# Score products of a causal attention: 128 instead of 256 columns for the half tiles

## The diff under test

In `scores` the first query tile is multiplied by the first key tile alone, and in `scores_t` the second key tile by the second query tile alone: two of the four products of each call have 128 columns instead of 256. The other two products, the masks, all readers and all waits are as they were.

```diff
                     for qt in range(2):
                         c0 = b * S + qt * P
-                        pe.matmul(SB[:, a, qt * S:(qt + 1) * S], qst[rs, hp, c0:c0 + P], kst[rs, hp, bs(b)],
+                        pe.matmul(SB[:, a, qt * S:qt * S + (qt + 1) * P], qst[rs, hp, c0:c0 + P],
+                                  kst[rs, hp, b * S:b * S + (qt + 1) * P],
                                   start=(qt == 0), stop=False, skip_group_check=True)
...
                     for half in range(2):
                         c0 = b * S + (1 - half) * P
-                        pe.matmul(TB[:, a, half * S:(half + 1) * S], kst[rs, hp, c0:c0 + P], qst[rs, hp, bs(b)],
+                        q0 = (1 - half) * P
+                        pe.matmul(TB[:, a, half * S + q0:(half + 1) * S], kst[rs, hp, c0:c0 + P],
+                                  qst[rs, hp, b * S + q0:(b + 1) * S],
                                   start=(half == 0), stop=False, skip_group_check=True)
```

## The program it belongs to

```python
Q = split_heads(Xn @ Wq + bq)
K = split_heads(Xn @ Wk + bk)
V = split_heads(Xn @ Wv + bv)
scores = jnp.einsum('bhqd,bhkd->bhqk', Q, K) / jnp.sqrt(jnp.float32(D_HEAD))
causal = jnp.tril(jnp.ones((n_ctx, n_ctx), dtype=bool))
scores = jnp.where(causal, scores, jnp.float32(-jnp.inf))
A = jax.nn.softmax(scores, axis=-1)
AV = jnp.einsum('bhqk,bhkd->bhqd', A, V)
```

## Baseline

| | before |
|---|---|
| time, median of 3 runs | 442.58 us (440.75 to 443.15) |
| span of the profiled execution | 439.9 us |
| PE busy | 367.2 us (83%) |
| DVE busy | 238.6 us (54%) |
| POOL busy | 231.9 us (53%) |
| ACT busy | 163.7 us (37%) |

### Its profile

One profiled execution on the slowest core, in us unless ns is written; L12 is line 12 of the kernel. 1 busy time (PEld: TensorE's weight loads), 2 busy tenths in 40 slices (PEclk: granted clock), 3 DMA queues, 4 the chain that ended last, 5 costly groups with the idle time before them and its releaser, 6 DMA issues.

```text
span 439.9 us, 7408 instructions
## 1 busy us (share of the span) xinstructions
PE 367.2 (83%) x2807; PEld 291.1 (66%) x2807; DVE 238.6 (54%) x500; ACT 163.7 (37%) x296; POOL 231.9 (53%) x210
## 2 busy tenths in 40 slices
PE   0281875789999989844796899899999999999996
PEld 0171654457877777843584678688888888888884
DVE  4771669674558866696868333235334234234235
ACT  2220732267856647612242322223232232232231
POOL 2441336977668886682664022565654654654530
PEclk9998898899999975855899599999999999999999
DMA  8300000007000000000740044190909063410002
GB/s 251 104 1 0 0 1 0 3 3 208 14 4 4 4 4 1 3 2 6 229 130 0 2 148 122 39 235 32 220 1 241 10 164 87 107 37 0 0 0 97
DMA packets 30079, 27.67 MB, mean 63 GB/s; under 512 B 18424, under 2 KB 26016, under 8 KB 30048
## 3 DMA queue, kind: packets, MB, share of 16 engines
q1 hardware_dynamic: 29552, 26.48, 22.6%
q10 hardware_dynamic: 496, 0.76, 0.8%
HBM read 25.93 MB, written 1.18 MB: 62 GB/s over the span
## 4 chain that ended last, share of the span: by engine, by line
PE 60%; DVE 22%; issue 6%; ACT 4%; POOL 4%; DMA 2%; SPq 1%; DVEq 0%; POOLq 0%; ACTq 0%
PE ps L459 43%; PE ps L1084 3%; DVE zs L1248 3%; PE ps L1039 2%; DMA wraw<-in_L_attn_Wo 2%; PE ps L1060 2%; PE ps L995 2%; PE ps L1043 2%; DVE prob L600 2%; DVE gh L623 2%; PE ps L1192 2%; PE ps L996 1%; PE ps L1063 1%; DVE mx L1421 1%; DVE pl L1300 1%
## 5 line engine op out<-in xcount | busy, mean ns | idle before, releaser
L459 PE MATMUL ps<-zth,gh 128*128 128x512 f32 x192 | 77.6, 404 | 0.7 <-issue 0.7
L459 PE MATMUL ps<-zth,gl 128*128 128x512 f32 x192 | 76.5, 398 | 0.0
L459 PE MATMUL ps<-ztl,gh 128*128 128x512 f32 x192 | 76.1, 396 | 0.0
L655 DVE TENSOR_TENSOR hf<-ps,tg 128x512 f32<-128x512 f32 x36 | 24.9, 692 | 86.6 <-POOL tg L365 86.6
L330 POOL TENSOR_TENSOR gl<-wstage,gh 128x768 fp32r<-128x768 f32 x24 | 45.0, 1877 | 49.8 <-DVE gh L623 49.8
L800 POOL TENSOR_TENSOR ptl<-pt,pth 128x384 f16<-128x384 f32 x64 | 58.7, 941 | 14.5 <-ACT pth L887 14.4
L365 POOL TENSOR_TENSOR tg<-sg,wb 128x512 f32<-128x512 f32 x36 | 47.0, 1310 | 24.3 <-ACT sg L445 24.3
L445 ACT ACTIVATE sg<-ps 128x512 f32<-128x512 f32 x36 | 21.5, 597 | 67.1 <-PE ps L459 67.1
L459 PEld LDWEIGHTS ps<-zth,gh 128*128 128x128 f32 x192 | 37.1, 193 | 8.7 <-issue 1.1
L459 PEld LDWEIGHTS ps<-zth,gl 128*128 128x128 f32 x192 | 36.8, 192 | 8.8
L459 PEld LDWEIGHTS ps<-ztl,gh 128*128 128x128 f32 x192 | 36.9, 192 | 8.0
(11 more groups left out here) (153 smaller groups left out, 706.4 us busy)
## 6 DMA issues: line engine op xcount, KB each, us to landing
wb<-routing_t SPq DMA_DIRECT2D x12, 384.0 KB, 4.7
wstage<-in_L_ffn_w_gate SPq DMA_DIRECT2D x16, 192.0 KB, 4.6
wstage<-in_L_ffn_w_up SPq DMA_DIRECT2D x16, 192.0 KB, 5.0
wstage<-in_L_ffn_w_down SPq DMA_DIRECT2D x8, 384.0 KB, 5.6
wb<-routing_t SPq DMA_DIRECT2D x12, 256.0 KB, 4.9
wb<-routing_t SPq DMA_DIRECT2D x20, 128.0 KB, 3.9
wb<-routing_t SPq DMA_DIRECT2D x8, 192.0 KB, 3.2
xs<-in_x SPq DMA_DIRECT2D x4, 256.0 KB, 7.5
```

Source lines behind the costliest of these rows:

```text
L459: mm = pe.matmul(dst, a, b, start=first and k == 0 and j == 0, stop=last and k == n - 1 and j == 2, skip_group_check=True)
L655: dve.tensor_tensor(hf[:, j, hs], ps[:, 2 + h, :], tg[:, j, hs], ALU.mult).then_inc(g["hmul"], 1)
```

## Expected

The prediction took TensorE to bound the kernel between 92 and 147 us; 41 calls at 0.18 us more add 7.4 us, hidden calls coming onto the path 1 us, giving 451 us, 8 times in 10 between 438 and 456.

## Timing with the edit

New time over old: 1.0113, so slower.

The changed kernel takes 447.25 us (median of 4 runs, 444.02 to 450.60) against 442.87 us before: a ratio of 1.0113, with a 95% interval of 1.0068 to 1.0159. In a second comparison on one chip it took 448.00 us (446.76 to 450.35) against 442.60 us, a ratio of 1.0144 (1.0083 to 1.0205). Taking columns away has made the kernel slower by about 5 us. The traces show two things that have to be read apart: the price of a call of the score products, and the clock that TensorE was granted.

A forecast was written before the change was run, and what follows sets the result against it.

The forecast's parts named there:

- The direction and the range: Whole kernel: slower by over 0.5% (chance 0.60), 451 us, 8 times in 10 between 438 and 456.
- TensorE bounds the kernel between 92 and 147 us: Loop over head pairs: TensorE busy for 52.53 of 55.00 us, one chain of 2.42 us a step.
- The doubt of a price by columns: Halved score products: against 0.055 us each by columns, a short product covers less of its 4-byte weight load.
- A halved product at about 0.20 us instead of 0.11: Score calls: priced like the router's products, two times 0.09 us more a call, 7.4 us over 41 calls.
- The 41 calls: Chain from 55 to 192 us: score products hold 18 of 137 us, some 41 of 64 calls at 0.44.
- That nothing changes if only the load limits: Halved score products: about 0.11 us each if only the load limits, time unchanged; within 0.5% had chance 0.12.
- The forecast of 438 us as the strongest other way: Score calls: priced by columns, 0.11 us saved in 41 calls, 4.5 us, 438 us; faster by over 0.5% had chance 0.28.

## Afterwards

### Why the prediction came out as it did

The main cause of the slowdown is TensorE's granted clock: with fewer columns in the score products its mean over the kernel fell from 0.913 to 0.888 of full speed, while a call of the score products cost as much as before. When useless bf16 products gave the columns back from step 25 on, with the narrow products left in place, the clock came back to 0.910 to 0.921 in seven of ten executions, and these took 442.4 us in the mean, the time of the kernel before; the three at 0.895 to 0.896 took 448.3 to 449.2 us.

- **The direction and the range** came out: slower, 451 us forecast with 438 to 456, 447.25 us measured. That was luck, since the cost that made the forecast slower did not exist, and the one that made the kernel slower was not in the sum.
- **"TensorE bounds the kernel between 92 and 147 us"** held: the chain of waits runs through it, step by step, with 2.42 us a step before and 2.40 us after.
- **The doubt of a price by columns, because a short product covers less of the load of its own 4-byte weights,** was right in the price. Four score products take 0.44 us with 256 columns in each, and 0.43 us with 128 or only 32 columns in two of them; with bf16 tiles in these two they take 0.34 us. Each 4-byte product thus costs at least 0.43 / 4 = 0.11 us at full clock, which is also what 256 columns cost. The 0.11 us a call that columns alone would have saved is hidden in that floor. The load as its cause fits these rows, but was not separated from another fixed price of a 4-byte product. The Trainium skill (TensorE: Matmul & The Clock Gate, section "LDWEIGHTS (loading the stationary operand)") has the load's time go by the columns of the weights, divided by 1.2 in ns; an estimate from that is 107 ns for 128 columns. The step of 0.11 us from product to product at full clock agrees; the trace's records of these loads last longer, 184 ns each, and overlap. At half clock the rows differ from that figure: four of the router's products with 32 columns took 0.85 us, 0.21 us each. The Trainium skill says in the section "Weight-path perf modes" of the same page that the fast load is for 128 weights of a type other than FP32. The trace fits, with 36 products on 16-bit weights in 0.89 us, 0.025 us each.
- **A halved product at about 0.20 us instead of 0.11, so that a call takes 0.18 us longer and 41 calls take 7.4 us longer,** is the step that failed. A call took no longer, at either clock: 0.75 us with its masks at full clock after and 0.76 us before, and 1.27 us at half clock in both kernels. The 0.20 us were read from the router's products, which ran between 159 and 162 us, at a clock of 0.50 from 160 us on; I set beside them the mean of a longer stretch, 0.73, and compared them with score products at full clock. In the kernel after, the same router products met a clock of 1.00, and four took 0.44 us, 0.11 us each. The term was a clock effect taken for a price. The 41 calls, a share of the chain divided by 0.44 us, were a little high too: the chain from 55 to 192 us holds 38, four of them at half clock.
- **That nothing changes if only the load limits** had the right price and the wrong end. It took the clock as given. The time saved inside a product was zero, but TensorE streamed fewer columns in the same time, and its clock was at half for longer: in the profiled execution from about 136 to 157 us, where the kernel before held 1.00 to beyond 157 us. A step took 3.49 instead of 2.40 us there.
- **The forecast of 438 us as the strongest other way** would have needed a price by columns. With 32 columns instead of 128 the kernel did not get faster by the 3 us that this would give, but took 451.56 us.

What stays open: why the clock falls in one execution and not in another of the same kernel. With narrow products only up to step 24 the kernel was as fast as before (ratio 0.9997), and yet its profiled execution had the same half-clock stretch; three of ten executions with the added products had a low clock as well. The runs show how often and how long it falls, not what decides it in a given execution. With narrow products from step 25 on alone the kernel took 447.15 us, so the later calls matter most; why they do was not tested.

### What to carry to other kernels

Before cutting columns from a product, look at what its price is made of: divide the chain's time of a row of equal products by their number, and compare it with that of products with other widths and types. If the weights' load sets it, fewer columns save nothing. And read the granted clock beside every price: a cut that saves no time on TensorE can still cost some, here about 5 us, when the clock is at half for longer after it, and a row taken at half clock is no price for a stretch at full clock.

### What the runs showed of the hardware

- 4-byte products with 128 columns of weights took 0.11 us each at full clock whether a part of them had 256, 128 or 32 columns. In the calls of this kernel, the columns from 128 up to 256 were free.
- A product of 4-byte operands with 32 columns, from the router, took 0.11 us at a clock of 1.00 and 0.21 us at 0.50.
- Busy time as the profile counts it did not tell where the clock would fall. Both kernels have a short wait for VectorE near 135 us: TensorE was busy for 0.52 us from 134 to 135 us in the kernel before, which held full clock, and for 0.47 us from 135 to 136 us in the changed kernel, which fell to half clock right after. Over the 5 us that end with this wait it was busy for 4.52 us before and 4.47 us after.
- Added work made a kernel faster: with 50 useless products of 128 columns the changed kernel took 444.3 us instead of 447.8 us in the mean of all executions, and 442.4 us in the seven of ten in which the clock stayed up.
